# Second layer of a four-layer graph network: turning the exponentials of its last attention by DMA

**Profile.** The page is one execution under the profiler, slowest core; times in us unless marked ns, Lnnn a source line. Parts: engine busy times, 40 slices in busy tenths (PEclk is TensorE's granted clock), DMA queues, the critical chain, the costliest instruction groups (busy, mean ns, idle before and its releaser), DMA issues. The chain is left out here.

```text
span 3138.6 us, 55707 instructions
## 1 busy us (share of the span) xinstructions
PE 2562.4 (82%) x14130; PEld 1266.1 (40%) x14130; DVE 2494.1 (79%) x4175; ACT 2306.8 (73%) x3003; POOL 2029.7 (65%) x1120
## 2 busy tenths in 40 slices
PE   6856666666848999999999999999996887695785
PEld 4411111111434555555555555555553554353231
DVE  5689999999677888888888888888885898434895
ACT  1578888888548888888888888888885776221664
POOL 2379999999637777777777777777774001101786
PEclk9989999999959999999999999999998999796898
DMA  6187787878329999999999999999996000001000
GB/s 197 43 197 210 210 209 207 209 207 211 91 37 181 182 183 184 183 183 183 184 183 183 184 183 182 182 184 183 183 184 113 1 0 1 29 1 45 7 4 27
DMA packets 1147508, 435.36 MB, mean 139 GB/s; under 512 B 1106608, under 2 KB 1109808, under 8 KB 1146288
## 3 DMA queue, kind: packets, MB, share of 16 engines
q1 hardware_dynamic: 1147440, 434.52, 65.4%
HBM read 155.43 MB, written 6.29 MB: 52 GB/s over the span
## 5 line engine op out<-in xcount | busy, mean ns | idle before, releaser
L1364 POOL TENSOR_TENSOR Ln<-Z,Hn 128x1024 f16<-128x1024 f32 x512 | 1093.3, 2135 | 352.9 <-ACT Hn L1524 351.4
L1573 DVE CUSTOM_DVE_ANT_0 Z<-psS,neg 128x1024 f32<-128x1024 f32 x512 | 625.3, 1221 | 179.8 <-PE psS L1409 153.9
L1514 ACT ACTIVATE Z<-Z,nb,TS 128x1024 f32<-128x1024 f32 x512 | 630.5, 1232 | 129.6 <-DVE nb L1583 128.2
L845 POOL TENSOR_TENSOR X<-elu,cc 128x1024 f32<-128x1024 f32 x256 | 601.8, 2373 | 50.0 <-DVE elu L905 25.7
L1524 ACT ACTIVATE Hn<-Z 128x1024 f16<-128x1024 f32 x512 | 541.2, 1057 | 55.9 <-ACT Z L1514 42.3
L1409 PE MATMUL psS<-XT,GT 128*128 (+1 forms) x2048 | 530.5, 382 | 3.8 <-DVE mx L1573 1.6
L1425 PE MATMUL psAtt<-EH,XP 128*128 128x512 f16 x1024 | 391.6, 382 | 62.1 <-DMA EL<-Ln 60.7
L1426 PE MATMUL psAtt<-EL,XP 128*128 128x512 f16 x1024 | 391.0, 382 | 0.0
L926 ACT ACTIVATE elu<-v,aggP 128x1024 f32<-128x1024 f32 x256 | 294.0, 1149 | 77.6 <-DVE v L897 73.1
L860 PE MATMUL psB<-BS,SEL 128*128 (+1 forms) x512 | 162.4, 400 | 219.0 <-DVE v L897 212.2
L897 DVE SCALAR_TENSOR_TENSOR v<-hT,aggP,psB 128x1024 f32<-128x1024 f32 x256 | 325.5, 1271 | 12.5 <-PE psB L860 11.9
(11 more groups left out here) (341 smaller groups left out, 4444.9 us busy)
## 6 DMA issues: line engine op xcount, KB each, us to landing
cc<-coef_rows SPq DMA_DIRECT2D x512, 256.0 KB, 4.1
EH<-Hn SPq DMA_TRANSPOSE x512, 3.3
EL<-Ln SPq DMA_TRANSPOSE x512, 3.3
adjT<-in_adjT SPq DMA_DIRECT2D x4, 1024.0 KB, 12.1
adjn<-in_adj SPq DMA_DIRECT2D x8, 512.0 KB, 5.9
X<-in_x SPq DMA_DIRECT2D x2, 2048.0 KB, 9.8
gP<-in_xT SPq DMA_DIRECT2D x8, 256.0 KB, 5.3
adjT<-adjH SPq DMA_DIRECT2D x1, 2048.0 KB
```

Of the source, the lines that this page charges most:

```text
L845: pool.tensor_tensor(out=y[:, k, :], in0=el[:, k, :], in1=cc[:, k, :], op=ALU.mult)\
L1364: pool.tensor_tensor(out=Ln[:, r, :], in0=Z[:, r, :], in1=Hn[:, r, :], op=ALU.subtract)\
L1514: act.activation(Z[:, r, :], Z[:, r, :], ACT.Exp, bias=nb[:, r:r + 1], scale=TS[q][:, 0:1], accum_out=rs[q][:, t:t + 1]).then_inc(S["exps" ...
L1573: dve.tensor_tensor_reduce(out=Z[:, r, :], in0=psS[t % 2][:, :], in1=neg[:, t, :], scale=1.0, scalar=LOWEST, op0=ALU.add, op1=ALU.max, acc ...
```

**Starting point.**

- median of 3 runs: 3141.8 us (3138.12 to 3143.94)
- profiled execution: 3140.36 us, span 3138.6 us
- busy, whole span: PE 82%, DVE 79%, ACT 73%, POOL 65%
- granted TensorE clock, mean: 0.947 of full speed
- heads stage: masks from 927.3 to 2391.0 us, 512 tiles
- last attention: masks from 2433.9 to 2646.0 us, 64 tiles

**Reference program.**

```python
def _L1_gnn_ref(flow_x, graph, Wh, bh, W_out, b_out):
    def gat_layer(x, graph, W, b):
        h = x @ W
        s = jnp.einsum('bnd,bmd->bnm', h, h) * graph
        s = jnp.where(s == 0.0, NEG_INF, s)
        a = jax.nn.softmax(s, axis=2)
        return jnp.einsum('bnm,bmd->bnd', a, h) + b
    heads = jax.vmap(lambda W, b: gat_layer(flow_x, graph, W, b))(Wh, bh)   # 8 heads of 128
    H, B, N, D = heads.shape
    cat = jnp.moveaxis(heads, 0, 2).reshape(B, N, H * D)
    x = jax.nn.leaky_relu(cat, negative_slope=0.01)
    out = gat_layer(x, graph, W_out, b_out)          # the last attention: the change is here
    return jax.nn.leaky_relu(out, negative_slope=0.01)

x = _layernorm(x + _L0_gnn_ref(...)); x = _layernorm(x + _L1_gnn_ref(x, adj, ...))
x = _layernorm(x + _L2_gnn_ref(...)); x = _layernorm(x + _L3_gnn_ref(...))
```

**Modification.** The exponentials of the last attention are handled as in the heads stage. ACT makes the high part `Hn` of a whole tile in SBUF, POOL the low part `Ln`, and SP turns each by a transposing DMA into EH and EL. PE's float32 turns, the reads of their PSUM tile by ACT and DVE, and that PSUM tile are gone. The eviction of psA moves from ACT to DVE, and the eviction, the turning back, the normalising and the finishing of both halves of a batch now come in tile steps of the next batch. `HP` holds all batches, and the turned features have a PSUM tile of their own.

```diff
+            @block.sync
+            def _(sp):
+                def turn(b, t, first=False):
+                    g, half, r = NT * b + t, t // 4, t % 4
+                    if r == 0 and not first:
+                        sp.wait_ge(S["o_ps"], 2 * b + half - 1)
+                        apart(sp, c)
+                    sp.wait_ge(S["hi"], g + 1)
+                    apart(sp, c)
+                    sp.dma_start_transpose(EH[half][:, :, cols(r)], Hn[:, r, :]).then_inc(hi_turned[r], 16)
+                    sp.wait_ge(S["lo"], g + 1)
+                    apart(sp, c)
+                    sp.dma_start_transpose(EL[half][:, :, cols(r)], Ln[:, r, :]).then_inc(lo_turned[r], 16)
...
             @block.gpsimd
             def _(pool):
+                def low(b, t, first=False):
+
+                    g, half, r = NT * b + t, t // 4, t % 4
+                    pool.wait_ge(S["hi"], g + 1)
+                    if not first or half:
+                        pool.wait_ge(lo_turned[r], 16 * (2 * b + half))
+                    pool.tensor_tensor(out=Ln[:, r, :], in0=Z[:, r, :], in1=Hn[:, r, :], op=ALU.subtract)\
+                        .then_inc(S["lo"], 1)
...
                 def unit(b, q, first=False, last=False):
-                    if not first:
-                        add_x(2 * b - 2, b - 1, 0)
-                        add_x(2 * b - 1, b - 1, 1)
+                    for t in range(NT):
+                        low(b, t, first)
+                        if t == 3 and not first:
+                            add_x(2 * b - 2, b - 1, 0)
+                        if t == 7 and not first:
+                            add_x(2 * b - 1, b - 1, 1)
...
             @block.tensor
+                def behind(b, t, early=False):
+                    if t == 2:
+                        turn_output(2 * b - 2, early)
+                        turned(b - 1, 1)
+                        attend(b - 1, 1, 0)
+                    if t == 3:
+                        attend(b - 1, 1, 4)
+                    if t == 6:
+                        turn_output(2 * b - 1)
...
-                        pe.wait_ge(S["exps"], g + 1)
-                        for k in range(2):
-                            if not (first and t == 0):
-                                pe.wait_ge(S["lo"], 2 * g - 1 + k)
-                            for j in range(4):
-                                end = pe.transpose(psE[k][:, cols(j)], Z[:, t % 4, cols(4 * k + j)], ident[:, :])
-                            end.then_inc(S["transposed"], 1)
...
             @block.scalar
+                def high(b, t, early=False):
+                    g, half, r = NT * b + t, t // 4, t % 4
+                    act.wait_ge(S["exps"], g + 1)
                     if not early:
-                        act.wait_ge(S["on_ps"], i)
-                    act.activation(OT[:, :], psA[:, :], ACT.Copy).then_inc(S["ot"], 1)
+                        act.wait_ge(S["lo"], g - 3)
+                        act.wait_ge(hi_turned[r], 16 * (2 * b + half))
+                    act.activation(Hn[:, r, :], Z[:, r, :], ACT.Copy).then_inc(S["hi"], 1)
...
             @block.vector
-                def low(b, t, between=None):
...
-                        dve.wait_ge(S["hi"], 2 * g + k + 1)
-                        dve.tensor_tensor(out=EL[half][:, 4 * k:4 * k + 4, cols(t % 4)],
-                                          in0=psE[k][:, :].rearrange("p (j n) -> p j n", n=P),
-                                          in1=EH[half][:, 4 * k:4 * k + 4, cols(t % 4)],
-                                          op=ALU.subtract).then_inc(S["lo"], 1)
+                def copy_output(i, early=False):
+                    dve.wait_ge(S["o_ps"], i + 1)
+                    if not early:
+                        dve.wait_ge(S["on_ps"], i)
+                    dve.tensor_copy(OT[:, :], psA[:, :]).then_inc(S["ot"], 1)
...
+                def behind(b, q, t, early=False):
+                    if t == 0:
+                        copy_output(2 * b - 2, early)
+                    if t == 3:
+                        normalise(2 * b - 2, 1 - q, 0)
+                        finish(2 * b - 2)
+                    if t == 4:
+                        copy_output(2 * b - 1)
+                    if t == 7:
+                        normalise(2 * b - 1, 1 - q, 1)
+                        finish(2 * b - 1)
```

More of the change, by code:

```diff
@@ L1722, in _ @@
                 dve.wait_ge(step, 8)
-        HP = [m.sb(f"HP{q}", [P, NT, 2 * D], F16) for q in range(2)]
+        RING = 4
+        HP = m.sb("HP", [P, NT, B, 2 * D], F16)
         XG = [m.sb(f"XG{q}", [P, N], F16) for q in range(2)]
@@ L1727, in l1_output @@
         XB = [m.sb(f"XB{q}", [P, N], F16) for q in range(2)]
-        mx = m.sb("mx", [P, 4])
-        nb = m.sb("nb", [P, 4])
+        mx = m.sb("mx", [P, RING])
+        nb = m.sb("nb", [P, RING])
         rs = [m.sb(f"rs{q}", [P, NT]) for q in range(2)]
         rinv = m.sb("rinv", [P, 4])
+        Hn = m.sb("Hn", [P, RING, N], F16)
+        Ln = m.sb("Ln", [P, RING, N], F16)
         EH = [m.sb(f"EH{k}", [P, NT, HALF], F16) for k in range(2)]
@@ L1736, in l1_output, with ahead @@
         psS = [m.ps(f"psS{i}", [P, N]) for i in range(2)]
-        psE = [m.ps(f"psE{i}", [P, HALF]) for i in range(2)]
         psA = m.ps("psA", [P, HALF])
         psB = m.ps("psB", [P, HALF])
-        psB16 = psB[:, :].bitcast(F16)
+        psX16 = m.ps("psX", [P, N], F16)
         S = {k: m.sem(k) for k in (
-            "h_hi", "h_lo", "xt_ps", "xt", "xg", "scores", "masked", "bias", "exps", "transposed", "hi", "lo",
+            "h_hi", "h_lo", "xt_ps", "xt", "xg", "scores", "masked", "bias", "exps", "hi", "lo",
             "o_ps", "ot", "on_ps", "rinv", "o1", "o2", "o3", "x")}
+        hi_turned = [m.sem(f"hi_turned{r}") for r in range(RING)]
+        lo_turned = [m.sem(f"lo_turned{r}") for r in range(RING)]
+        def ahead(b, q, t, last):
+            return (b, q, t + 2) if t < NT - 2 else None if last else (b + 1, 1 - q, t - NT + 2)
         def phases(eng, unit):
@@ L1753, in l1_output, with unit @@
         with nc.Block() as block:
+            @block.sync
[11 more added lines that the diff above has]
+                    sp.dma_start_transpose(EL[half][:, :, cols(r)], Ln[:, r, :]).then_inc(lo_turned[r], 16)
+                def unit(b, q, first=False, last=False):
+                    for t in range(NT):
+                        turn(b, t, first)
+                phases(sp, unit)
             @block.gpsimd
             def _(pool):
+                def low(b, t, first=False):
[5 more added lines that the diff above has]
+                        .then_inc(S["lo"], 1)
                 def add_x(i, b, half):
@@ L1773, in _, with turn @@
             def _(pe):
-                def turn(b, q):
+                def turn(b):
                     pe.wait_ge(S["h_lo"], b + 1)
                     for t in range(NT):
-                        last = pe.transpose(psB16[:, cols(t)], HP[q][:, t, :], c["ident16"][:, :])
+                        last = pe.transpose(psX16[:, cols(t)], HP[:, t, b, :], c["ident16"][:, :])
                     last.then_inc(S["xt_ps"], 1)
@@ L1785, in scores, with turned, attend, turn_output @@
                     last.then_inc(S["scores"], 1)
-                def attend(q, half, j0):
+                def turned(b, half, early=False):
+                    if not early:
+                        pe.wait_ge(S["ot"], 2 * b + half)
+                    for r in range(RING):
+                        pe.wait_ge(hi_turned[r], 16 * (2 * b + half + 1))
+                        pe.wait_ge(lo_turned[r], 16 * (2 * b + half + 1))
+                def attend(b, half, j0):
                     for j in range(j0, j0 + 4):
-                        pe.matmul(psA[:, :], HP[q][:, j, :], EH[half][:, j, :], start=(j == 0), stop=False)
-                        last = pe.matmul(psA[:, :], HP[q][:, j, :], EL[half][:, j, :], start=False, stop=(j == NT - 1))
+                        pe.matmul(psA[:, :], HP[:, j, b, :], EH[half][:, j, :], start=(j == 0), stop=False)
+                        last = pe.matmul(psA[:, :], HP[:, j, b, :], EL[half][:, j, :], start=False, stop=(j == NT - 1))
                     if j0:
                         last.then_inc(S["o_ps"], 1)
-                def turn_output(i):
+                def turn_output(i, early=False):
                     pe.wait_ge(S["ot"], i + 1)
+                    if not early:
+                        pe.wait_ge(S["o1"], i)
                     for t in range(4):
@@ L1799, in turn_output @@
                     last.then_inc(S["on_ps"], 1)
+                def behind(b, t, early=False):
[7 more added lines that the diff above has]
+                        turn_output(2 * b - 1)
                 def unit(b, q, first=False, last=False):
                     for t in range(NT):
-                        g = NT * b + t
@@ L1804, in unit @@
[L1804 to L1807, removed]
+                        new = ahead(b, q, t, last)
```

(91 more changed lines are left out.)

**Effect.** New time over old: 1.0146, so slower.

The changed kernel takes 3188.65 us (3182.42 to 3189.09, 4 runs) against 3141.91 us before (4 runs): the ratio is 1.0146, with a 95% interval of 1.0128 to 1.0163. It is slower by about 47 us.

A forecast was written before the change was run, and what follows sets the result against it. DVE (about 2.9 us per tile) and the DMA turning (2.86) were the near limits, taken as 3.0: 23 us less, minus 6 to 7 for the end and perhaps 1 for filling, net about 15 less: 3127 us, range 3113 to 3143.

The forecast's parts named there:

- DVE's own load: Last attention: with two subtractions removed and two evictions added, DVE was to need about 2.2 us per tile.
- The waits behind POOL: Last attention: SBUF-only DVE operations slowed beside POOL's subtractions were to cost 5 to 6 us per batch, 0.7 per tile.
- ten operations: Last attention: the SBUF-only DVE operations per batch (split, repeat, finish), in four bursts, expected to wait behind POOL.
- The step that failed: Last attention: DVE at about 2.9 us, near the turning's limit, was taken to give a pace of 3.0 us per tile.
- DMA limit of 2.86: Last attention: turning two transfers per tile was to allow the heads stage's pace, 2.86 us per tile.
- The longer end: End of the last attention: 22 us from the last mask instead of 15.6, 6 to 7 more.
- The way to the other side: Last attention: all ten DVE operations wait out POOL, 3.4 us per tile plus longer end, 3150 us; slower had 0.09.

**Why the prediction was wrong.**

**Forecast and result.** The forecast was 3127 us, range 3113 to 3143, faster; the kernel took 3188.65 us against 3141.91, 47 us slower. Moving the low part from DVE to POOL and the turning from PE to DMA was to lower the pace of the last attention from 3.37 to 3.0 us per tile; it rose to 3.94.

**The main cause.** The kernel is slower because DVE's copies, scalings and subtractions between SBUF tiles are held up while POOL subtracts, and because the change puts them where another engine, or DVE's next mask, waits for them. The four copies that repeat the turned features take 5.4 to 5.7 us instead of 1.7 (4.8 at the first hand-over), and the two operations that split the features of the next batch 2.9 to 4.2 instead of 1.2. The copies lie on the one chain by which a batch hands over to the next, and the split stands in DVE's list between two masks. With POOL's subtraction cut to an eighth of its columns (seven eighths of the low part left out), DVE's busy time in the stage fell by 45.0 us (187.5 to 142.5), the stage by 44.4 us, and the kernel took 3143.2 us, the time of before. That run also shortens POOL's own work, but the time went where DVE's lengthened operations are: of the 44.3 us between the first and the last mask, 23.7 lie in the seven gaps between masks that hold the copies and 16.8 in the seven that hold the split, and at six of seven hand-overs the gap shrank by the same 3.6 to 3.9 us as its four copies. The waits of the copies were also taken out alone, with POOL's work whole, by reading them from PSUM: 683 to 694 ns each (medians), none waiting, and 3167.3 us, 21.4 us less. For the split there is no such run; its share rests on the place of the gaps.

The Trainium skill, page "SBUF — State Buffer", section "Who interferes with whom", says that a VectorE instruction with two SBUF inputs, or a copy or tensor_scalar in a 2-port mode, contends with a GpSimd instruction that reads SBUF, for a port pair that the two engines share, and that the later of the two is blocked until the first has finished. The trace agrees: the second operation of the split, with two SBUF inputs, takes 2264 ns as median beside POOL and 752 before, and two of the four copies at each hand-over take up to 2373 ns instead of 419, while the eviction from PSUM takes 686 ns as median both beside POOL's whole subtraction and beside the one cut to an eighth.

**DVE's own load: right, in part by luck.** It was to fall to about 2.2 us per tile without waits. With POOL narrowed DVE was busy for 142.5 / 64 = 2.23 us per tile. But the 2.2 was reached by taking the removed operations from the pace of 3.37 us and not from DVE's load of 202.1 / 64 = 3.16, which would have given 1.96. That too would have been off, as the removed operations overlapped with their neighbours: added up line by line DVE's operations came to 222 us before, against 202.1 busy.

**The waits behind POOL: right in size, wrong in place.** The forecast had 5 to 6 us per batch, 0.7 us per tile, from ten operations. It is 45.0 / 64 = 0.7 us per tile, or 6.4 us for each of the seven hand-overs, nearly all from six of the ten. The four that finish the output hardly wait (median 426 ns for the last of them), since POOL, whose list has the addition of that output next, is then itself waiting for them.

**The step that failed: the pace was taken from DVE's load.** The waits were added to the load, 2.9 us, and rounded up to a pace of 3.0 against a DMA limit of 2.86. The load came out as forecast (187.5 / 64 = 2.93 us), the pace did not (3.94), and neither was the limit: DVE was idle for 84 of 271 us and the DMA share was 0.58. The sum had no term for the hand-over from one batch to the next, and that is where the pace comes from, a chain in which the engines wait for each other in turn: last mask of a batch on DVE, copy of the turned features on ACT, repeats on DVE, first scores on PE, first mask of the next. Before, the repeats stood one tile step earlier, with other work of the tile behind them, and hand-overs took no more than 2.5 us from mask to mask; the change puts them behind the last mask, and the gap is 10.7 to 11.2 us (11.9 at the first). PE is idle for 11.25 us in it, and falls to half speed.

**Even without the waits there was no gain.** With POOL narrowed the pace was 3.23 us per tile, 8.4 us less from the first to the last mask than before; the end was 7.5 us longer and the first mask 3.1 us later, which ate it. Moving split, turn, copy and repeats ahead by one tile step, so that a mask stands behind the repeats, gave 12.2 us (3131.0 us). The same sort of move by two steps (the split by one) with POOL's work whole gave 3.8 us (3184.9): the waits went along, and PE now stood behind the split for up to 5.9 us. What holds the stage at 3.03 us per tile after the smaller move, PE's idle time, its half speed after it, or the order of its products, was not separated. The half speed is the smaller part of the loss: with 40 unused products put into PE's idle time, the scores began at full speed at two hand-overs, and the time from the last mask to the second of the next batch fell there by 1.4 and 1.6 us, some 10 us for seven by estimate, against 47.

**The longer end: right.** It was to be 22 us from the last mask instead of 15.6, and was 23.2.

**The way to the other side** that was named, DVE waiting for POOL at every one of ten operations and 3150 us, had the right cause and was still 39 us short, for the same reason: it too added waits to a load.

**What to carry to other kernels.**

When work moves to POOL, list DVE's operations that have SBUF operands, and ask for each whether another engine waits for it: there a wait costs its full length even where DVE has idle time. An operation that reads PSUM instead can be the better one there, though it is slower by itself (0.69 against 0.42 us here, and 21 us won). And a busy sum gives only a lower bound on the pace: walk the hand-over between two rounds of the loop, engine by engine in their order, and see that each product is made a step ahead of the one who needs it.

**What was not expected of the hardware.**

- The waits depend on the phase. A two-input operation of the same kind in the finishing of the output takes 426 ns as median and 2082 at most (at the end of the stage, beside four subtractions of POOL in a row); the one in the split takes 2264 ns as median.
- PE was at full speed until about 2517 us, 4 us after its last product, then went to half speed and kept it for some 7 us of unbroken work. With 40 products put into that idle time, the clock was at half speed for the next scores at five hand-overs, with only 2.6 to 3.0 us idle behind the products, and at full speed at one with 3.0 us idle: the idle time alone does not tell. The Trainium skill, page "Perfetto Trace Analysis", section "Matmul Optimizations", advises back-to-back matmuls in batches because the engine scales its power with utilization; the trace agrees in that the granted clock was 0.50 behind the idle times of 11.25 and 2.64 us.
- A transfer that turns a tile lands after 2.7 us here and after 3.3 us in the heads stage, where the DMA share is 0.96 instead of 0.58.
